# A four-layer graph network on one chip: new queue orders in the last stages, and idle matmuls ahead of the first two recurrent steps

## The chip, the cores and the metric

The kernel runs on all 8 cores of one Trainium2 chip. The cores form two dies, 0 to 3 and 4 to 7, and do not talk to each other: 16 graphs are split two to a core. The metric is the device time of the slowest core in microseconds. Before the change it is 139.96 us, the median of three runs (139.89 to 139.99).

## What is computed

Each graph has 512 nodes with 128 features and a weighted 512x512 adjacency. Four layers follow each other, each closed by adding its input and a layer norm:

```
x = layernorm(x + L0(x, adj))   # degree-normalised aggregation, linear, relu
x = layernorm(x + L1(x, adj))   # 4 rounds: adj^T (h w), then a GRU cell on (m, h)
x = layernorm(x + L2(x, adj))   # attention: masked softmax of leaky_relu(e_s + e_r), times x W
x = layernorm(x + L3(x, adj))   # degree-normalised aggregation, linear, bias
```

## The kernel before, in words

Each core holds its two graphs, called X and Y, whole in SBUF; a graph is four tiles of 128 nodes, and a "half" is two of them. Every engine has its own instruction list written out by hand, and semaphores tie the lists together. Each engine works strictly in the order of its list, so the order of calls at the end of each engine's block is what the change edits. DVE is VectorE, ACT is ScalarE, POOL is GpSimd, PE is TensorE, SP issues the transfers.

**Steps.** The GRU layer is eight steps, `step(0)` to `step(7)`, that alternate between X and Y: step 0 is round 0 of X, step 1 round 0 of Y, step 2 round 1 of X. On PE a step is 12 matmuls into bank `b_u` (adjacency times state, in three parts of two-part numbers), 18 more into `b_hn`, `b_r`, `b_z`, `b_xn`, and four transposes of the next state into `b_t` (`turn`). `step(0)` waits for `hn_hi`, `hn_lo` of X and for the copies `agg_y` of layer 0. `step(1)` waits for `hn_hi`, `hn_lo` of Y, which DVE and ACT make from the normalised `x1` of Y; `turn(1)` on PE transposes that same `x1`. Between step 0 and `turn(1)` PE also has eight tiny matmuls (`first_times_wa`) and the product of two weight matrices (`fold`).

**Attention.** Per graph: PE broadcasts the sender term to all rows (`att_bcast`, bank `b_hn` or `b_z`), DVE adds it to the mask and takes the row maximum of each tile (`att_max`, one per tile, followed per half by `att_minus_max` and `att_minus_leaky`), ACT applies the leaky slope (`att_logits`) and the exponential with its row sum (`att_exp`), DVE takes the reciprocal of the sum (`att_inverse`), POOL multiplies the features by it (`att_weight`, tile `xs`), and PE aggregates (`att_agg`), which waits tile by tile for `xs`. `attention_terms` on DVE makes the sender and receiver terms; for Y it waits for `inverse_std` on POOL (a power, tile `rstd`), which waits for the second half of `post_res(Y)` on DVE. Then follow `agg_copy`, `att_lin`, `att_moments`, `inverse_std("att")` on POOL and `att_norm` on DVE, whose output is again called `xs`.

**Layer 3.** PE aggregates (`l3_agg`, per half of the source tiles), ACT copies the two halves of the result (`agg_copy("l3")`), PE multiplies by the weights (`l3_lin`), DVE adds the input (`l3_moments`, first instruction at L963) and takes the moments, POOL the power, and ACT (`l3_norm(X)`, `l3_norm(Y, 0)`) or DVE (`l3_norm(Y, 1)`) normalises; SP then stores.

**Idle matmuls.** The kernel already has `keep_warm(4, s)`: four matmuls whose result nobody reads, in PE's waits of the attention layer.

Of the kernel before, what the change touches and what calls it, by code (L numbers as in the profile page):

```python
# [24 lines left out]
P = 128  # L25
# [6 lines left out]
X, Y = 0, 1  # L32
# [4 lines left out]
def gnn_kernel(nc, x_in, adj_in, mask_in, k0_in, w1t_in, wiht_in, whht_in, bih_in, bhh_in,  # L37
# [10 lines left out]
    with ExitStack() as ctx:  # L48
# [135 lines left out]
        def half(h):  # L184
            return range(h * HT, (h + 1) * HT)
# [45 lines left out]
        def _(pe):  # L231
# [16 lines left out]
            def fold(layer):  # L248

                pe.wait_ge(fold_loaded, 16 * 2)  # L250
                if layer == 0:

                    pe.wait_ge(relu_ready[X], NT)
                elif layer == 1:

                    pe.wait_ge(relu_ready[Y], NT)
                else:
                    pe.wait_ge(wg_lo_ready, layer)
                nc.tensor.matmul(fold_banks[layer][:, 0:G], w1t[:, layer, :], wiht[:, layer, :],
                                 start=True, stop=True).then_inc(folded, 1)  # L260
# [20 lines left out]
            def first_times_wa(s):  # L281
                pe.wait_ge(hT_ready, s + 1)
                if s == X:
                    pe.wait_ge(relu_ready[Y], HT)
                    pe.wait_ge(wa_ready, 2)
                else:
                    pe.wait_ge(x1wa_ready, 1)
                times_wa(b_lin, s).then_inc(x1wa_done, 1)
# [38 lines left out]
            def l0_lin(s):  # L327
                pe.wait_ge(k0_loaded, 16)
                if s == Y:

                    pe.wait_ge(at_act[Y], ACT_TILES[Y])
                for h in HALVES:
                    linear("l0", s, h, k0, True)

            def turn(q):

                layer, s = graph_of(q)
                if layer == 0:
                    pe.wait_ge(x1_ready[s], 2)
                else:  # L340
                    pe.wait_ge(h_ready, q - 1)
                for t in range(NT):
                    src = x1[s][:, t, :] if layer == 0 else hT[s][:, cols(t)]
                    last = nc.tensor.transpose(b_t[:, cols(t)], src, ident[:])  # L344
                last.then_inc(t_done, 1)
# [8 lines left out]
            def step(q, after_u=(), after_h=(), after_r=(), last=()):  # L354
# [58 lines left out]
                for piece in last:  # L413
                    piece()

            def keep_warm(n, s):

                pe.wait_ge(var_ready["gru"][s], 2)
                for _ in range(n):
                    nc.tensor.matmul(agg_banks["att"][s][0][:], wh_hi[:, 0, 0:P], hT_hi[Y][:], start=True, stop=True)  # L420
# [54 lines left out]
            def l3_agg(s, ks):  # L475
                aggregate("l3", s, ks, xs[s], at[s], lambda t: (xs3_ready[s], t // HT + 1))

            def l3_lin(s):

                pe.wait_ge(xs3_ready[s], 2)  # L480
                for h in HALVES:
                    linear("l3", s, h, w3, True)
# [7 lines left out]
            l0_agg(Y)  # L490
            attention_vectors()
            turn(0)
            step(0, after_u=[lambda: l0_lin(Y), centred_vectors],
                 last=[lambda: first_times_wa(X), lambda: fold(1), lambda: turn(1)])
            step(1, after_h=[lambda: turn(2)], last=[lambda: first_times_wa(Y), lambda: fold(2)])
            step(2, after_h=[lambda: turn(3)], last=[lambda: fold(3), lambda: turn_diagonal(X)])
            step(3, after_h=[lambda: turn(4)], last=[lambda: turn_diagonal(Y)])
# [18 lines left out]
            att_lin(Y)  # L516
            l3_agg(X, (1,))
            l3_agg(X, half(1))
            l3_lin(X)
            l3_agg(Y, half(0))  # L520
            l3_agg(Y, half(1))
            l3_lin(Y)

# [2 lines left out]
        def _(act):  # L526
# [168 lines left out]
            agg_copy("att", Y, 1)  # L695
            agg_copy("l3", X, 0)
            agg_copy("l3", X, 1)
            l3_norm(X, 0)
            l3_norm(X, 1)
            agg_copy("l3", Y, 0)  # L700
            agg_copy("l3", Y, 1)
            l3_norm(Y, 0)


# [1 line left out]
        def _(dve):  # L706
# [308 lines left out]
            def att_maxima(s, h):  # L1015
                for t in half(h):
                    att_max(s, t)
                att_minus_max(s, h)
                att_minus_leaky(s, h)

            att_maxima(X, 0)
            post_res(Y, 0)
            att_inverse(X, 0)
            post_res(Y, 1)
            att_inverse(X, 1)
            state_times_wa(Y)
            sum_times_wa(Y)
            att_maxima(X, 1)
            attention_terms(Y)
            att_maxima(Y, 0)  # L1030
            att_inverse(X, 2)
            att_inverse(X, 3)
            att_maxima(Y, 1)
            att_agg_copy(X, 0)
            att_inverse(Y, 0)
            att_agg_copy(X, 1)
            att_inverse(Y, 1)
            att_moments(X, 0)
            att_moments(X, 1)
            att_inverse(Y, 2)  # L1040
            att_norm(X, 0)
            att_inverse(Y, 3)
            att_norm(X, 1)
            l3_biased(X, 0)
            l3_biased(X, 1)
# [17 lines left out]
        def _(pool):  # L1063
# [101 lines left out]
            att_weight(X, 0)  # L1165
            att_weight(X, 1)
            inverse_std("gru", Y, 1)
            norm_state(Y, 0)
            att_weight(X, 2)
            att_weight(X, 3)  # L1170
            norm_state(Y, 1)
            att_weight(Y, 0)
            att_weight(Y, 1)
            inverse_std("att", X, 0)
            inverse_std("att", X, 1)
            att_weight(Y, 2)
            att_weight(Y, 3)
            inverse_std("att", Y, 0)
            inverse_std("att", Y, 1)
            for s in GRAPHS:  # L1180
# [48 lines left out]
```

## Time and profile before

The profiled execution took 138.73 us; its slowest core has a span of 137.0 us from first to last instruction, so 1.73 us lie around the span.

| | |
|---|---|
| median of the runs | 139.96 us |
| profiled execution, slowest core | 138.73 us |
| span of that core | 137.0 us |
| spans of the eight cores | 134.0 to 137.0 us |
| PE busy | 113.3 us, 83% |
| DVE busy | 96.9 us, 71% |
| ACT busy | 73.6 us, 54% |
| POOL busy | 55.2 us, 40% |

Busy shares are a mean over stages. The GRU steps are one long stretch in which PE does not pause; ahead of them, and in the attention and last layers, all engines wait for each other. The page also gives the granted TensorE clock: 1.00 is 2.4 GHz and 0.50 is 1.2 GHz. In a timeline, the column in brackets is the time that the engine stood idle before the row, and what released it. Consecutive matmuls overlap: the distance from start to start is what one of them costs, not its duration.

### The profile page before, as it was taken

How to read it: one execution, taken by the hardware profiler on the slowest of the kernel's cores; microseconds unless marked ns; L12 is line 12 of the kernel's file. 1: busy time of each engine (PE TensorE's matmuls, PEld its weight loads, DVE VectorE, ACT ScalarE, POOL GpSimd, SP SyncE). 2: the span in 40 equal slices, each digit the busy share in tenths (PEclk: the TensorE clock that was granted, in tenths of full speed). 3: DMA queues.
4: the chain of work that ended last, by engine and by line, in shares of the span. 5: the costliest groups of instructions: out<-in, count | busy, mean ns of one | idle time of the engine just before them, and what ended most of it. 6: DMA issues, size and time to landing. Idle time of an engine off the chain costs nothing.

```text
span 137.0 us, 1772 instructions; the slowest of 8 cores (134.0 to 137.0 us)
## 1 busy us (share of the span) xinstructions
PE 113.3 (83%) x540; PEld 92.0 (67%) x540; DVE 96.9 (71%) x278; ACT 73.6 (54%) x151; POOL 55.2 (40%) x75
## 2 busy tenths in 40 slices
PE   0557979399949999999999999999997859799530
PEld 0447868278817887878788888888875558698320
DVE  0229699705979798897584958577999787669371
ACT  3448698536444544775747574663435895211602
POOL 3134574370886203304708130300694665342221
PEclk9999999959995999999999999999999999999995
DMA  3999970000000000000000000000000000000112
GB/s 96 150 362 214 319 242 22 0 0 2 5 0 0 0 0 5 0 0 0 0 0 0 2 0 5 0 0 0 0 2 0 5 0 0 0 0 0 36 43 77
DMA packets 3753, 5.43 MB, mean 40 GB/s; under 512 B 928, under 2 KB 2080, under 8 KB 3744
## 3 DMA queue, kind: packets, MB, share of 16 engines
q1 hardware_dynamic: 3744, 5.33, 13.9%
q8 instruction: 4, 0.07, 0.2%
q14 instruction: 5, 0.04, 0.1%
HBM read 4.80 MB, written 0.52 MB: 39 GB/s over the span
## 4 chain that ended last, share of the span: by engine, by line
PE 54%; DVE 23%; DMA 7%; issue 4%; SPq 3%; ACT 3%; POOL 2%; POOLq 1%; DVEq 0%
PE b_u L350 7%; DMA a_raw_y<-in_adj 7%; PE b_u L351 6%; PE b_u L352 6%; SPq L207 3%; PE b_r L351 3%; PE b_r L352 3%; PE b_r L350 3%; PE b_t L344 2%; DVE stats_x L721 2%; PE b_z L351 2%; PE b_z L350 2%; PE b_z L352 2%; PE b_agg L300 2%; DVE xs_y L783 2%
## 5 line engine op out<-in xcount | busy, mean ns | idle before, releaser
L1099 POOL TENSOR_TENSOR rstd_x<-ve_x,exps 128x2 f32<-128x2 f32 x8 | 6.2, 769 | 15.8 <-DVE ve_x L729 11.4
L1099 POOL TENSOR_TENSOR rstd_y<-ve_y,exps 128x2 f32<-128x2 f32 x8 | 5.7, 716 | 15.4 <-DVE ve_y L729 6.2
L613 ACT ACTIVATE uT_hi<-b_u 128x512 fp32r<-128x512 f32 x8 | 4.8, 600 | 13.2 <-PE b_u L352 13.2
L826 DVE TENSOR_TENSOR uT_lo<-b_u,uT_hi 128x512 fp32r<-128x512 f32 x8 | 5.5, 691 | 7.6 <-ACT uT_hi L613 7.6
L1132 POOL TENSOR_TENSOR hT_lo_y<-hT_y,hT_hi_y 128x512 fp32r<-128x512 f32 x4 | 5.1, 1286 | 13.3 <-ACT hT_hi_y L568 12.6
L1132 POOL TENSOR_TENSOR hT_lo_x<-hT_x,hT_hi_x 128x512 fp32r<-128x512 f32 x4 | 5.2, 1289 | 11.7 <-ACT hT_hi_x L568 9.1
L626 ACT ACTIVATE rg<-b_r,half_b 128x512 f32<-128x512 f32 x8 | 5.5, 688 | 8.1 <-PE b_r L352 8.1
L837 DVE SCALAR_TENSOR_TENSOR rg<-rg,hb 128x512 f32<-128x512 f32 x8 | 6.6, 821 | 3.4 <-ACT rg L626 3.4
L350 PE MATMUL b_u<-a_hi_x,hn_hi_x 128*128 128x512 f32 x16 | 7.4, 463 | 0.9 <-ACT agg_y L551 0.9
L631 ACT ACTIVATE zg<-b_z,half_b 128x512 f32<-128x512 f32 x8 | 5.5, 689 | 4.7 <-PE b_z L352 4.7
L350 PE MATMUL b_u<-a_hi_y,hn_hi_y 128*128 128x512 f32 x16 | 7.0, 439 | 1.1 <-issue 1.1
L1124 POOL TENSOR_TENSOR wh_lo<-whht,wh_hi 128x384 fp32r<-128x384 f32 x4 | 4.3, 1069 | 8.9 <-ACT wh_hi L543 8.9
L636 ACT ACTIVATE ng<-rg,bih 128x512 f32<-128x512 f32 x8 | 5.8, 724 | 2.7 <-DVE rg L842 2.5
L853 DVE SCALAR_TENSOR_TENSOR ng<-zg,ng 128x512 f32<-128x512 f32 x8 | 6.3, 791 | 1.0 <-ACT ng L636 0.8
L351 PE MATMUL b_u<-a_lo_y,hn_hi_y 128*128 128x512 f32 x16 | 7.0, 436 | 0.0
L352 PE MATMUL b_u<-a_hi_y,hn_lo_y 128*128 128x512 f32 x16 | 6.9, 430 | 0.0
L351 PE MATMUL b_u<-a_lo_x,hn_hi_x 128*128 128x512 f32 x16 | 6.9, 429 | 0.0
L352 PE MATMUL b_u<-a_hi_x,hn_lo_x 128*128 128x512 f32 x16 | 6.9, 428 | 0.0
L753 DVE CUSTOM_DVE_ANT_0 picked<-a_raw_x,ident 128x128 f32<-128x128 f32 x4 | 1.2, 294 | 7.2 <-DMA a_raw_x<-in_adj 7.2
L842 DVE TENSOR_TENSOR rg<-b_xn,rg 128x512 f32<-128x512 f32 x8 | 5.5, 690 | 0.2
L622 ACT ACTIVATE hb<-b_hn,bhh 128x512 f32<-128x512 f32 x8 | 5.5, 682 | 0.2
L1119 POOL TENSOR_TENSOR a_lo_y<-a_raw_y,a_hi_y 128x512 fp32r<-128x512 f32 x4 | 5.5, 1401 | 0.0
(349 smaller groups left out, 383.2 us busy)
## 6 DMA issues: line engine op xcount, KB each, us to landing
a_raw_x<-in_adj SPq DMA_DIRECT2D x4, 256.0 KB, 5.2
a_raw_y<-in_adj SPq DMA_DIRECT2D x4, 256.0 KB, 7.6
wiht<-in_wiht SPq DMA_DIRECT2D x1, 768.0 KB, 10.9
whht<-in_whht SPq DMA_DIRECT2D x1, 768.0 KB, 10.2
x_x<-in_x SPq DMA_DIRECT2D x1, 256.0 KB, 6.9
x_y<-in_x SPq DMA_DIRECT2D x1, 256.0 KB, 9.3
w1t<-in_w1t SPq DMA_DIRECT2D x1, 256.0 KB, 8.8
out<-xo_x SPq DMA_DIRECT2D x2, 128.0 KB, 1.7
```

Of the source, the lines that this page charges most:

```text
L350: nc.tensor.matmul(bank[:], w_hi, m_hi, start=start, stop=False)
L351: nc.tensor.matmul(bank[:], w_hi, m_lo, start=False, stop=False)
L352: return nc.tensor.matmul(bank[:], w_lo, m_hi, start=False, stop=stop)
L622: nc.scalar.activation(hb[:], b_hn[:], ACT.Identity, bias=bhh[:, layer, 2:3], scale=0.5)
L626: nc.scalar.activation(rg[:], b_r[:], ACT.Tanh, bias=half_b[:, layer, 0:1], scale=0.25)\
L631: nc.scalar.activation(zg[:], b_z[:], ACT.Tanh, bias=half_b[:, layer, 1:2], scale=0.25)\
L636: nc.scalar.activation(ng[:], rg[:], ACT.Tanh, bias=bih[:, layer, 2:3], scale=0.5)\
L826: nc.vector.tensor_tensor(uT_lo[:], b_u[:], uT_hi[:].bitcast(F32), ALU.subtract)\
L837: m = tick(nc.vector.scalar_tensor_tensor(rg[:], rg[:], 1.0, hb[:], ALU.add, ALU.mult))
L853: w = tick(nc.vector.scalar_tensor_tensor(ng[:], zg[:], 1.0, ng[:], ALU.subtract, ALU.mult))
L1099: nc.gpsimd.tensor_tensor(rstd[s][:, ts], ve[s][:, ts], exps[:, NT:NT + HT], ALU.pow)\
L1132: nc.gpsimd.tensor_tensor(hT_lo[s][:], hT[s][:], hT_hi[s][:].bitcast(F32), ALU.subtract)\
```

## The change

Four matmuls without a reader go ahead of `step(0)`, ten ahead of `turn(1)`, and four more behind it. On PE the first half of Y's aggregation of layer 3 goes ahead of X's linear. On ACT both copies of Y's aggregate go ahead of X's last normalisation. On DVE X's third and fourth maximum and X's reciprocals move forward past Y's residuals and maxima, Y's first reciprocals move back behind X's second copy, Y's last two ahead of X's second moments. On POOL the third weight of X goes ahead of the first state of Y, and the last two weights of Y go ahead of the second power of X.

```diff
+            def keep_warm_early(n, spare_bank):
+
+                pe.wait_ge(wh_hi_ready, 1)
+                for _ in range(n):
+                    nc.tensor.matmul(spare_bank[:, 0:G], wh_hi[:, 0, 0:P], wh_hi[:, 0, :], start=True, stop=True)
...
             turn(0)
+            keep_warm_early(4, b_hn)
             step(0, after_u=[lambda: l0_lin(Y), centred_vectors],
-                 last=[lambda: first_times_wa(X), lambda: fold(1), lambda: turn(1)])
+                 last=[lambda: first_times_wa(X), lambda: fold(1), lambda: keep_warm_early(10, b_u), lambda: turn(1),
+                       lambda: keep_warm_early(4, b_u)])
...
             l3_agg(X, half(1))
+            l3_agg(Y, half(0))
             l3_lin(X)
-            l3_agg(Y, half(0))
             l3_agg(Y, half(1))
...
+            agg_copy("l3", Y, 0)
+            agg_copy("l3", Y, 1)
             l3_norm(X, 0)
             l3_norm(X, 1)
-            agg_copy("l3", Y, 0)
-            agg_copy("l3", Y, 1)
...
             att_maxima(X, 0)
+            att_max(X, 2)
             post_res(Y, 0)
             att_inverse(X, 0)
+            att_max(X, 3)
+            att_minus_max(X, 1)
+            att_minus_leaky(X, 1)
+            att_inverse(X, 1)
             post_res(Y, 1)
-            att_inverse(X, 1)
             state_times_wa(Y)
             sum_times_wa(Y)
-            att_maxima(X, 1)
+            att_inverse(X, 2)
             attention_terms(Y)
+            att_inverse(X, 3)
             att_maxima(Y, 0)
-            att_inverse(X, 2)
-            att_inverse(X, 3)
             att_maxima(Y, 1)
             att_agg_copy(X, 0)
+            att_agg_copy(X, 1)
             att_inverse(Y, 0)
-            att_agg_copy(X, 1)
             att_inverse(Y, 1)
             att_moments(X, 0)
+            att_inverse(Y, 2)
+            att_inverse(Y, 3)
             att_moments(X, 1)
-            att_inverse(Y, 2)
             att_norm(X, 0)
-            att_inverse(Y, 3)
...
+            att_weight(X, 2)
             norm_state(Y, 0)
-            att_weight(X, 2)
             att_weight(X, 3)
...
             inverse_std("att", X, 0)
-            inverse_std("att", X, 1)
             att_weight(Y, 2)
             att_weight(Y, 3)
+            inverse_std("att", X, 1)
```

PE's list around step 0's last instructions and the first of step 1, as a difference. `b_lin<-wa_c` are the eight tiny matmuls, `b_agg<-wiht,w1t` is the fold, `b_t<-ident,x_y` is `turn(1)`, and L420 are the new matmuls:

```order
 L278 MATMUL b_lin<-wa_c,hT_x 128x2 x4
 L259 MATMUL b_agg<-wiht,w1t 128x384
+L420 MATMUL b_u<-wh_hi 128x384 x10
 L344 MATMUL b_t<-ident,x_y 128x128 x4
+L420 MATMUL b_u<-wh_hi 128x384 x4
 L350 MATMUL b_u<-a_hi_y,hn_hi_y 128x512
```

Ten new instructions stand between the fold and the transposes of Y, four between these and step 1; the same four-fold block into `b_hn` stands between `turn(0)` and step 0.

PE's list in layer 3, as a difference. `b_agg`, `b_lin` take X's aggregate, `b_r`, `b_xn` Y's, and `b_t`, `b_u<-w,agg_x` is X's linear:

```order
 L300 MATMUL b_agg<-at_x,xs_x 128x256 x2
 L300 MATMUL b_lin<-at_x,xs_x 128x256 x2
+L300 MATMUL b_r<-at_y,xs_y 128x256 x2
+L300 MATMUL b_xn<-at_y,xs_y 128x256 x2
 L315 MATMUL b_t<-w,agg_x 128x128 x2
 L315 MATMUL b_u<-w,agg_x 128x128 x2
-L300 MATMUL b_r<-at_y,xs_y 128x256 x2
-L300 MATMUL b_xn<-at_y,xs_y 128x256 x2
```

X's linear now stands behind four matmuls that need the first half of Y's normalised features.

POOL's list in the attention layer before. `rstd` is a power, `xs<-x,rden` a weight, `x_y<-y_y` the state of Y:

```order
L1113 TENSOR_SCALAR x_y<-y_y,moments_y,rstd_y 128x128 x2
L1106 TENSOR_TENSOR xs_y<-x_y,rden_y 128x128 x2
L1099 TENSOR_TENSOR rstd_x<-ve_x,exps 128x2 x2
L1106 TENSOR_TENSOR xs_y<-x_y,rden_y 128x128 x2
L1099 TENSOR_TENSOR rstd_y<-ve_y,exps 128x2 x2
```

And after:

```order
L1124 TENSOR_SCALAR x_y<-y_y,moments_y,rstd_y 128x128 x2
L1117 TENSOR_TENSOR xs_y<-x_y,rden_y 128x128 x2
L1110 TENSOR_TENSOR rstd_x<-ve_x,exps 128x2
L1117 TENSOR_TENSOR xs_y<-x_y,rden_y 128x128 x2
L1110 TENSOR_TENSOR rstd_x<-ve_x,exps 128x2
```

Y's third and fourth weight stood behind both powers of X and now stand behind one. On DVE the two reciprocals that they read stand, in the same way, ahead of X's second moments and no longer behind them.

## Rows read from the trace of the kernel before

**Rows 1.** Spans of the cores: first to last instruction, mean granted clock.

```profile
core 1: 135.7 us, clock 0.977
core 5: 137.0 us, clock 0.962
```

**Rows 2.** Stretches, core 5: length; busy PE, PEld, DVE, ACT, POOL; clock; DMA; GB/s.

```profile
24.00:27.70 3.70, 1.45 (x9) 1.06 (x9) 2.75 (x7) 2.24 (x7) 1.10 (x3) 1.00 0.00 0
27.70:31.10 3.40, 3.40 (x10) 2.63 (x9) 0.00 (x0) 1.01 (x2) 2.51 (x2) 0.50 0.00 0
...
41.40:44.70 3.30, 3.30 (x9) 2.53 (x9) 3.27 (x4) 1.58 (x4) 2.25 (x2) 0.50 0.00 0
...
98.00:113.00 15.00, 11.92 (x64) 9.21 (x64) 13.29 (x54) 10.29 (x22) 10.77 (x15) 1.00 0.01 2
```

**Rows 3.** The same view of core 1.

```profile
27.70:31.10 3.40, 3.40 (x21) 2.93 (x20) 0.32 (x3) 2.05 (x6) 2.54 (x2) 1.00 0.00 0
41.00:44.00 3.00, 3.00 (x8) 2.34 (x7) 2.96 (x4) 1.05 (x4) 1.40 (x2) 0.50 0.00 0
```

**Rows 4.** Timeline of PE on core 5, steps 0 and 1: start, us, instruction, [idle before].

```profile
27.02 0.48 PE L350 MATMUL b_u<-a_hi_x,hn_hi_x 128*128 128x512 f32 x1 [0.89 <-ACT agg_y L551]
...
31.44 0.61 PE L315 MATMUL b_lin<-k,agg_y 128*128 128x128 f32 x4
...
39.45 0.66 PE L344 MATMUL b_t<-ident,x_y 128*128 128x128 f32 x4 [1.00 <-DVE x_y L742]
41.19 0.61 PE L350 MATMUL b_u<-a_hi_y,hn_hi_y 128*128 128x512 f32 x1 [1.08 <-issue]
...
45.61 0.39 PE L350 MATMUL b_hn<-hT_hi_y,wh_hi 128*128 128x512 f32 x1
```

**Rows 5.** The same on core 1, step 0.

```profile
27.36 0.47 PE L350 MATMUL b_u<-a_hi_x,hn_hi_x 128*128 128x512 f32 x1 [0.88 <-ACT agg_y L551]
...
30.20 0.60 PE L315 MATMUL b_lin<-k,agg_y 128*128 128x128 f32 x4
```

**Rows 6.** Timeline of DVE on core 5 ahead of step 1.

```profile
35.41 0.60 DVE L742 TENSOR_SCALAR x_y<-y_y,moments_y,rstd_y 128x128 f32<-128x128 f32 x2
...
36.88 2.51 DVE L742 TENSOR_SCALAR x_y<-y_y,moments_y,rstd_y 128x128 f32<-128x128 f32 x2
40.09 0.99 DVE L820 SCALAR_TENSOR_TENSOR hn_lo_y<-x_y,hn_hi_y 128x512 fp32r<-128x512 f32 x1 [0.70 <-ACT hn_hi_y L557]
```

**Rows 7.** Timeline of DVE on core 5, attention and layer 3.

```profile
107.73 0.34 DVE L896 TENSOR_TENSOR ecol_y<-ecol_y,rstd_y 128x8 f32<-128x8 f32 x1
...
122.50 0.73 DVE L742 TENSOR_SCALAR xs_y<-b_z,moments_y,rstd_y 128x128 f32<-128x128 f32 x2
...
127.81 0.22 DVE L972 SCALAR_TENSOR_TENSOR shift_x<-moments_x,rstd_x 128x2 f32<-128x2 f32 x2
130.78 0.43 DVE L963 TENSOR_TENSOR y_y<-b_z,x3b_y 128x256 f32<-128x256 f32 x1 [2.74 <-PE b_z L315]
```

**Rows 8.** Timeline of PE on core 5, attention and layer 3.

```profile
117.37 0.70 PE L300 MATMUL b_r<-att_y,xs_y 128*128 128x256 f32 x2 [0.79 <-POOL xs_y L1106]
...
123.55 0.61 PE L315 MATMUL b_t<-w,agg_x 128*128 128x128 f32 x4
...
124.74 1.03 PE L300 MATMUL b_r<-at_y,xs_y 128*128 128x256 f32 x4
125.60 1.03 PE L300 MATMUL b_xn<-at_y,xs_y 128*128 128x256 f32 x4
...
130.06 0.68 PE L315 MATMUL b_z<-w,agg_y 128*128 128x128 f32 x4 [1.70 <-ACT agg_y L551]
```

**Rows 9.** Timeline of ACT on core 5, same stretch.

```profile
114.73 0.19 ACT L651 ACTIVATION_READ_ACCUMULATOR att_y<-att_y,nmx_y 128x1 f32 x1
...
128.00 1.65 ACT L600 ACTIVATE xo_x<-y_x,shift_x,rstd_x 128x128 f32<-128x128 f32 x4 [3.87 <-DVE shift_x L972]
```

**Rows 10.** Timeline of POOL on core 5, attention.

```profile
115.44 1.52 POOL L1099 TENSOR_TENSOR rstd_x<-ve_x,exps 128x2 f32<-128x2 f32 x2 [1.32 <-DVE ve_x L932]
```

## The prediction

> **What bounds the kernel now.** I read the spans of the cores first, then the granted clock by stretches, then the timelines of PE and DVE where PE waits. The slowest core is core 5 with 137.0 us, and core 1 has 135.7 us at a higher mean clock [rows 1]. The reader should see in the stretches that core 5's clock is at 0.50 (1.2 GHz) from 27.7 to 31.1 and again from 41.4 to 44.7 us [rows 2], which is the first part of step 0 and of step 1. Ahead of the first, PE was busy for 1.45 of 3.70 us; ahead of the second it stood idle for 1.00 us before `turn(1)` and 1.08 us before step 1 [rows 2, 4]. Core 1 keeps 1.00 through step 0 and has only the low stretch in step 1, 0.50 from 41 to 44 us [rows 3]. The clock by stretches on the other cores reads the same way: core 3 has both, the remaining five only the one in step 1. Between the steps PE does not pause, so time won ahead of step 2 should move everything behind it. In the last stage DVE stands idle for 2.74 us until Y's linear arrives, and that linear waits 1.70 us for ACT's copy of Y's aggregate, which is queued behind X's normalisation, 1.65 us from 128.00 [rows 7 to 9]. Before that, PE waits 0.79 us at 117.37 for Y's third weighted tile [rows 8].
>
> **The clock, steps 0 and 1.** The twelve `b_u` matmuls of step 0 take 31.44 - 27.02 = 4.42 us on core 5 and 30.20 - 27.36 = 2.84 us on core 1 [rows 4, 5]. A low stretch so costs 1.58 us. Step 1's twelve take 45.61 - 41.19 = 4.42 us [rows 4], the same price. If the new matmuls keep the clock up, core 5 wins 1.6 us in step 0 and 1.6 us in step 1, core 1 only the latter. What speaks for it: from 98 to 113 us PE is busy for 11.92 of 15.00 us with idle matmuls in its waits, and the clock stays at 1.00 [rows 2]. With the four new ones PE's busy time ahead of step 0 goes from 1.45 to about 2.1 of 3.70 us; that is a smaller share than the 0.79 of that stretch, and the reason why I keep a chance for a fall.
>
> **What the new matmuls cost.** The trace has none of 384 columns. 512 columns cost 2.84/12 = 0.237 us from start to start [rows 5]; by columns 384 would cost 0.178 us. I take 0.18, bounds 0.178 and 0.237. Four ahead of step 0 are 0.7 to 0.95 us in a gap of 0.89 us [rows 4]: nothing, at worst 0.1 us. Ten ahead of `turn(1)` are 1.8 to 2.4 us in a gap of 1.00 us plus some 0.25 us in which the fold's end overlaps the next start: `turn(1)` is 0.55 us late, at worst 1.1. That is hidden: step 1 waits for `hn_lo_y`, which DVE makes from 40.09 to 41.08 us [rows 6], while `turn(1)` ends at 40.11 us [rows 4], so 0.97 us are free. Behind `turn(1)` four more, 0.7 to 0.95 us, fill the wait of 1.08 us: 40.11 + 0.55 + 0.7, less the 0.2 us of overlap, is 41.16 us against 41.19. I book 0.1 us, bounds 0 and 0.8. Queued behind the late `turn(1)` are ACT's copies `hT_hi`, `hT` and POOL's `hT_lo` of Y; step 1 reads these only after its twelve `b_u` matmuls, 2.8 us later, about 1 us after they are there. A second effect: DVE's work of step 0 (`hT_x`, `wg_lo`, `uT_lo`) shifts by 1.6 us and not by 3.1, but `turn(2)`, which needs `hT_x`, comes only after six more matmuls, some 1.4 us into the gates. I find it just in time and book nothing; worst 0.3 us.
>
> **Layer 3.** Y's copies no longer wait for X's normalisation, so the wait of 1.70 us on PE goes; but what is late next is DVE: after `shift_x`, which ends at 128.03 us, it can start Y's moments at once and not at 130.78, so 2.75 us are there to win [rows 7]. On condition that X's linear, now behind `l3_agg(Y, half(0))`, starts no later than at 123.55 us as today. These eight matmul records cost 2 x (125.60 - 124.74) = 1.72 us [rows 8]. So PE must reach the end of X's aggregation 1.7 us earlier, and Y's first normalised half, ready today at 122.50 + 0.73 = 123.23 us [rows 7], must be there by 121.8.
>
> **Attention.** Both hang on PE's start of Y's third and fourth tile at 117.37 us. Today the exponential of the fourth tile is done at 114.92 us [rows 9], but the weights wait behind both powers of X, 115.44 to 116.96 us [rows 10]. Now they wait for one. Price of the move: `attention_terms(Y)` comes later, since X's maxima stand ahead of the residuals whose power it needs. The maxima used to run beside that power, which takes 1.52/2 = 0.76 us [rows 10]; now nothing but two tiny sums and a reciprocal, about half of it, hides it. I estimate a start at 108.1 and not at 107.73 us [rows 7], so Y's maxima and exponentials come 0.3 to 0.4 us later: the fourth exponential at 115.25 us. From the end of POOL's queue today, 116.96 us, to PE's start at 117.37 is 0.41 us [rows 8, 10]; so a tile's weight costs 0.4. With X's first power of 0.76 us between, POOL ends the third weight at 115.6 and the fourth at 116.0 us. PE is through with Y's first two tiles 0.79 us before 117.37 [rows 8], and 0.8 us earlier again by my estimate, because X's last two weights no longer wait for the reciprocals behind Y's maxima, so that X's aggregation is done when DVE leaves these maxima and its copies can follow at once. It starts the third tile at 115.65 us, 1.7 us earlier than today; the estimated 0.8 is the soft part, bounds 0 and 1.0. From there PE's list has no wait: X's aggregation ends at 121.8 us, Y's first half of features is ready at 121.4 (its linear also 1.8 us earlier), so `l3_agg(Y, half(0))` runs to 123.5 and X's linear starts at 123.5, as today. The end moves by the DVE idle time alone: 2.75 us. X's second moments wait on DVE for Y's last exponential, 0.6 us, and X's third and fourth tile are needed only at 119 us: cover enough.
>
> The extra POOL work beside DVE has one more risk. The pair of `x_y` at 36.88 us took 2.51 us on DVE while POOL ran `a_lo_y`, the same form at 35.41 took 0.60 us [rows 6]. The Trainium skill (SBUF — State Buffer, SBUF: two separate sides) says that VectorE and GpSimd share one port pair as an exclusive lock, taken for a whole instruction by whichever starts first, if DVE reads two SBUF inputs or uses a two-port mode. The trace agrees, 2.51 against 0.60 us. By that rule `attention_terms(Y)`, two SBUF inputs, may sit out X's third weight, which now falls there; by the row alone, 0.34 us [rows 7], it does so today behind another POOL operation. I keep 0.3 us either way.
>
> **The sum.** Core 5: 137.0 - 1.6 - 1.6 + 0.1 - 2.75 = 131.15 us. Core 1: 135.7 - 1.6 + 0.1 - 2.75 = 131.5 us; the other cores lie under it. The slowest span is then 131.5, 5.5 us less than now. The profiled execution would take 138.73 - 5.5 = 133.2 us. The runs shown are 1.23 us above that execution, so their median becomes 139.96 - 5.5 = 134.5 us.
>
> **The rivals.**
> - *X's linear comes late.* If Y's weights gain nothing (one wait on DVE too many, say the reciprocals behind the exponentials), `l3_agg(Y, half(0))` starts at 123.55 and X's linear 1.72 us later. The tail gains 2.75 - 1.72 = 1.0 us, in all 3.8: 136.2 us. For it: the walk through four queues has an error of half a microsecond. Against: the wait of 0.79 us is in the trace [rows 8], and half of what is asked for.
> - *The clock still falls on one core.* Which cores fall ahead of step 0 differs, so it depends on how the stretch lies to the work, and one core of eight is enough. One low stretch kept on the slowest core: 134.5 + 1.2 to 1.6 = 136.0 us. Both stretches kept in the worst core: 3.1 us less won, and `turn(1)` late besides, 137.7 us. For it: only four matmuls stand ahead of step 0. Against: 98 to 113 us [rows 2].
> - *Slower than before.* X's linear is queued behind work that needs Y's features. If these come d later than today, DVE's moments of X start at 123.23 + d + 1.72 + 0.65 and no longer at 124.20, and the end moves by d - 1.35 us; with 2.8 us won in the steps it decides the sign from d = 4.1 us on. At d = 5 the time is 140.8 us. Nothing in the rows makes Y's chain 4 us longer.
> - *The matmuls cost more than their gaps* (0.237 us each): 0.8 us late in step 1 with the clock kept, 135.3 us.
>
> **Chances.** Forecast 134.5 us (133.8 to 135.5, the fourth rival in it): 0.60. X's linear late: 0.16. Clock falls: 0.18. Slower: 0.03. Better than forecast, when the runs' slow core is one that has both falls: 0.03. The range 133.5 to 137.0 us leaves the worst clock case and the slower one out. A measurement of this kernel can tell 0.2% from no change: faster 0.95, same 0.02, slower 0.03.
>
> **What would show it.** The clock at 1.00 from 24 to 98 us on all cores, twelve `b_u` matmuls in 2.8 us in steps 0 and 1, and step 1 beginning 1.5 us earlier on a core that fell in step 0. DVE without idle time between `shift_x` and Y's moments; X's linear at its old distance behind step 7. Wrong, if PE waits ahead of `l3_agg(Y, half(0))`, if a stretch at 0.50 remains before step 2, or if idle time of DVE turns up at the reciprocals for more than 1 us.

## The result, and the profile after

The change makes the kernel faster: 135.3 us in the median of four runs (135.01 to 135.86), against 139.98 us for the kernel before beside it, a ratio of 0.973 with a 95% interval of 0.966 to 0.980. In a later comparison, where the same kernel ran again, it was 134.91 against 138.75 us, a ratio of 0.974 (0.969 to 0.979). The forecast was 134.5 us. The medians in this document are of all runs and the ratios of the runs in the chip's fast state alone, so with few runs, as for the orders alone (two of four fast), the two need not match.

The profiled execution of the changed kernel took 135.36 us. This is the span of its slowest core, to be read against [rows 1]; the fastest has 130.6 us:

```profile
core 1: 133.6 us, clock 0.965
```

The slowest span was 137.0 and is 133.6 us, where 131.5 was forecast. From the profile page after, the busy shares and the head of the chain that ended last:

```profile
PE 114.2 (85%) x558; PEld 93.6 (70%) x558; DVE 95.5 (71%) x278; ACT 73.9 (55%) x151; POOL 56.1 (42%) x75
...
PE 65%; DVE 17%; DMA 7%; issue 3%; SPq 2%; POOL 2%; POOLq 1%; ACT 0%; DVEq 0%
```

The chain before was PE 54%, DVE 23%, ACT 3%: ACT has left it, and PE carries more of it.

The stretches of core 1 after, to be read against [rows 2, 3] (length; busy time of PE, PEld, DVE, ACT, POOL with counts; granted clock; DMA share; GB/s):

```profile
24.00:27.70 3.70, 3.49 (x21) 3.07 (x19) 2.81 (x10) 2.69 (x6) 2.41 (x3) 1.00 0.00 0
...
31.10:45.00 13.90, 13.90 (x76) 11.85 (x75) 11.18 (x23) 7.58 (x17) 9.67 (x8) 1.00 0.00 1
45.00:98.00 53.00, 53.00 (x255) 42.90 (x254) 41.76 (x68) 31.32 (x54) 16.26 (x16) 1.00 0.00 1
```

No stretch at 0.50 is left between 24 and 113 us, on this core or any other, and PE is busy without a gap from 31.1 to 98 us. The 3.49 us of the first line are not the work of the four new matmuls: `turn(0)` starts at 27.27 us here, behind a wait of only 0.21 us, so the stretch holds PE's work of layer 0. PE's timeline of core 1 in steps 0 and 1, to be read against [rows 4, 5]:

```profile
27.27 0.66 PE L344 MATMUL b_t<-ident,x_x 128*128 128x128 f32 x4 [0.21 <-DVE x_x L750]
27.69 0.95 PE L420 MATMUL b_hn<-wh_hi 128*128 128x384 f32 x4
28.82 0.47 PE L350 MATMUL b_u<-a_hi_x,hn_hi_x 128*128 128x512 f32 x1 [0.18 <-issue]
...
31.66 0.60 PE L315 MATMUL b_lin<-k,agg_y 128*128 128x128 f32 x4
...
38.22 2.20 PE L420 MATMUL b_u<-wh_hi 128*128 128x384 f32 x10
40.25 0.60 PE L344 MATMUL b_t<-ident,x_y 128*128 128x128 f32 x4
40.61 0.96 PE L420 MATMUL b_u<-wh_hi 128*128 128x384 f32 x4
41.45 0.47 PE L350 MATMUL b_u<-a_hi_y,hn_hi_y 128*128 128x512 f32 x1
...
44.27 0.39 PE L350 MATMUL b_hn<-hT_hi_y,wh_hi 128*128 128x512 f32 x1
...
54.70 0.60 PE L344 MATMUL b_t<-ident,hT_y 128*128 128x128 f32 x4
```

The twelve `b_u` matmuls take 31.66 - 28.82 = 2.84 us in step 0 and 44.27 - 41.45 = 2.82 us in step 1, where they took 4.42 us with the clock at 0.50 for most of them. The waits of 1.00 and 1.08 us are filled, and that of 0.89 us ahead of step 0 is 0.18 us. The ten idle matmuls take 40.25 - 38.22 = 2.03 us, so 0.203 us each.

The ends of the attention layer and of layer 3 on the same core, first PE, then DVE (against [rows 7, 8]):

```profile
114.39 0.59 PE L300 MATMUL b_xn<-att_y,xs_y 128*128 128x256 f32 x2
114.98 0.70 PE L300 MATMUL b_r<-att_y,xs_y 128*128 128x256 f32 x2
...
121.16 1.03 PE L300 MATMUL b_r<-at_y,xs_y 128*128 128x256 f32 x4
...
122.88 0.61 PE L315 MATMUL b_t<-w,agg_x 128*128 128x128 f32 x4
...
125.50 0.61 PE L315 MATMUL b_z<-w,agg_y 128*128 128x128 f32 x4
```

```profile
99.38 0.69 DVE L866 SCALAR_TENSOR_TENSOR hT_y<-qz,ng 128x512 f32<-128x512 f32 x1
...
107.08 0.29 DVE L904 TENSOR_TENSOR ecol_y<-ecol_y,rstd_y 128x8 f32<-128x8 f32 x1 [0.52 <-POOL rstd_y L1110]
...
111.43 0.42 DVE L952 COPY agg_x<-b_agg 128x256 f32<-128x256 f32 x1
...
123.53 0.42 DVE L971 TENSOR_TENSOR y_x<-b_t,x3b_x 128x256 f32<-128x256 f32 x1 [1.87 <-PE b_t L315]
...
127.29 0.42 DVE L971 TENSOR_TENSOR y_y<-b_z,x3b_y 128x256 f32<-128x256 f32 x1
```

Ahead of Y's moments, the DVE operation at 127.29 us, DVE is not idle any more, and the wait of 0.79 us on PE ahead of Y's third tile is gone. But DVE now waits 1.87 us for X's linear ahead of X's moments (123.53), where it had no idle time before. The same places on core 5 before, first PE, then DVE:

```profile
25.48 0.66 PE L344 MATMUL b_t<-ident,x_x 128*128 128x128 f32 x4 [1.37 <-DVE x_x L742]
...
55.95 0.60 PE L344 MATMUL b_t<-ident,hT_y 128*128 128x128 f32 x4
...
115.99 0.59 PE L300 MATMUL b_xn<-att_y,xs_y 128*128 128x256 f32 x2
```

```profile
100.60 0.69 DVE L858 SCALAR_TENSOR_TENSOR hT_y<-qz,ng 128x512 f32<-128x512 f32 x1
...
112.71 0.42 DVE L944 COPY agg_x<-b_agg 128x256 f32<-128x256 f32 x1 [0.48 <-PE b_agg L300]
...
124.20 0.42 DVE L963 TENSOR_TENSOR y_x<-b_t,x3b_x 128x256 f32<-128x256 f32 x1
```

The last state (`hT_y`) starts at 99.38 us after and at 100.60 us before, so a time of core 1 after plus 1.22 us stands against the rows of before.

For a comparison that does not depend on when a core starts, I cut the span at four instructions: S, the start of `turn(0)`; T, the start of `turn(3)`; H, the last `hT_y` on DVE; then DVE's first operations on the moments of X and of Y in layer 3. Behind the latter 6.2 to 6.5 us remain on most cores, and 7.05 us at most. The stretch T to H is 44.63 to 44.69 us on every core of every kernel. On core 1 after, S to T is 54.70 - 27.27 = 27.43 us; on core 5 before it is 55.95 - 25.48 = 30.47 us.

| kernel | S to T | H to X's moments | X's to Y's moments | H to Y's moments |
|---|---|---|---|---|
| before | 28.9 on six cores, 30.45 on two | 23.59 | 6.58 | 30.17 |
| after | 27.4 on all eight | 24.15 | 3.76 | 27.91 |

So a core gains 1.46 us in the steps if it had one low stretch and 3.03 us if it had two, and every core gains 2.26 us in the tail.

### The profile page after: what moved, and what is told of

Same layout as the page of the kernel before. It is cut to its first block, busy times and chain, and to the rows that moved or that the text cites. A ratio compares the mean times of both kernels' runs of the same rounds, so it can differ in the third digit from the quotient of the medians.

```text
span 133.6 us, 1808 instructions; the slowest of 8 cores (130.6 to 133.6 us)
## 1 busy us (share of the span) xinstructions
PE 114.2 (85%) x558; PEld 93.6 (70%) x558; DVE 95.5 (71%) x278; ACT 73.9 (55%) x151; POOL 56.1 (42%) x75
## 4 chain that ended last, share of the span: by engine, by line
PE 65%; DVE 17%; DMA 7%; issue 3%; SPq 2%; POOL 2%; POOLq 1%; ACT 0%; DVEq 0%
DMA a_raw_y<-in_adj 7%; PE b_u L350 6%; PE b_u L352 6%; PE b_u L351 5%; PE b_agg L300 4%; PE b_t L344 3%; PE b_r L351 3%; PE b_r L352 3%; PE b_r L350 3%; PE b_z L351 2%; PE b_z L350 2%; PE b_z L352 2%; PE b_r L300 2%; DVE stats_x L729 2%; PE b_xn L300 2%
## 5 line engine op out<-in xcount | busy, mean ns | idle before, releaser
L1110 POOL TENSOR_TENSOR rstd_x<-ve_x,exps 128x2 f32<-128x2 f32 x8 | 6.2, 769 | 16.0 <-DVE ve_x L737 10.4
L1143 POOL TENSOR_TENSOR hT_lo_y<-hT_y,hT_hi_y 128x512 fp32r<-128x512 f32 x4 | 5.5, 1378 | 13.2 <-ACT hT_hi_y L576 11.9
L350 PE MATMUL b_u<-a_hi_x,hn_hi_x 128*128 128x512 f32 x16 | 6.7, 418 | 0.2 <-issue 0.2
L350 PE MATMUL b_u<-a_hi_y,hn_hi_y 128*128 128x512 f32 x16 | 6.4, 400 | 0.0
L352 PE MATMUL b_u<-a_hi_x,hn_lo_x 128*128 128x512 f32 x16 | 6.3, 394 | 0.0
L352 PE MATMUL b_u<-a_hi_y,hn_lo_y 128*128 128x512 f32 x16 | 6.3, 394 | 0.0
L351 PE MATMUL b_u<-a_lo_x,hn_hi_x 128*128 128x512 f32 x16 | 6.3, 392 | 0.0
L351 PE MATMUL b_u<-a_lo_y,hn_hi_y 128*128 128x512 f32 x16 | 6.2, 390 | 0.0
L300 PE MATMUL b_agg<-at_x,xs_x 128*128 128x256 f32 x16 | 5.7, 480 | 0.0
```

Of the source, the lines that this page charges most:

```text
L300: last = nc.tensor.matmul(agg_banks[kind][s][h][:, 0:HN], lhs[:, t, :], rhs[:, t, h * HN:(h + 1) * HN], start=(t == 0), stop=(t == NT - 1))
L350: nc.tensor.matmul(bank[:], w_hi, m_hi, start=start, stop=False)
L351: nc.tensor.matmul(bank[:], w_hi, m_lo, start=False, stop=False)
L352: return nc.tensor.matmul(bank[:], w_lo, m_hi, start=False, stop=stop)
L1110: nc.gpsimd.tensor_tensor(rstd[s][:, ts], ve[s][:, ts], exps[:, NT:NT + HT], ALU.pow)\
L1143: nc.gpsimd.tensor_tensor(hT_lo[s][:], hT[s][:], hT_hi[s][:].bitcast(F32), ALU.subtract)\
```

## The experiments

The first four separate the idle matmuls from the orders and ran on one chip, with the kernel before at 139.4 us.

**The idle matmuls alone.** Before, plus all 18 matmuls:

```
+            keep_warm_early(4, b_hn)
-                 last=[lambda: first_times_wa(X), lambda: fold(1), lambda: turn(1)])
+                 last=[lambda: first_times_wa(X), lambda: fold(1), lambda: keep_warm_early(10, b_u), lambda: turn(1),
+                       lambda: keep_warm_early(4, b_u)])
```

> The kernel before with only the 18 idle matmuls added (4 ahead of step 0, 10 ahead of turn(1), 4 behind it), all queue orders of the last stages as before. Clock theory: no stretch at 0.50 between 24 and 125 us on any core, and from turn(0) to turn(3) 27.4 us on every core, where the kernel before has 28.9 on a core with one low stretch and 30.5 on one with two; behind turn(3) nothing changes. Time 2.0 to 3.1 us under the kernel before, 137.4 us. Rival, the steps gain nothing by themselves and all 4.7 us are in the last stages: time within 0.4 us of the kernel before, since turn(1) comes 0.6 us later.

Measured: 137.56 us, ratio 0.988 (0.981 to 0.995). S to T is 27.4 us on all cores, the tail 30.17 us as before.

**The orders alone.** After, without those lines.

> The changed kernel without the idle matmuls: only the queue orders of the last stages. Clock theory: the stretches at 0.50 are back, one ahead of or in step 1 on each core and one in step 0 on some; the stretch from the end of step 7 to the end is 2.1 to 2.3 us shorter than before, as in the changed kernel. Time 2.1 to 2.3 us under the kernel before, 137.8 us. Rival, the last stages win only because the steps are faster: gain under 1 us.

Measured: 139.11 us, ratio 0.989 (0.980 to 0.999). The tail is 27.91 us on every core, as in the changed kernel; S to T is 28.85 us, and 30.4 us on cores 3 and 6. In these distances the two halves of the change add up: each alone gives what it gives in the changed kernel. The ratios agree with that within their intervals (0.988 times 0.989 is 0.977, and the whole has 0.973). PE on core 3 of this kernel shows the low clock in both steps:

```profile
26.16 0.66 PE L344 MATMUL b_t<-ident,x_x 128*128 128x128 f32 x4 [1.73 <-DVE x_x L742]
27.71 0.47 PE L350 MATMUL b_u<-a_hi_x,hn_hi_x 128*128 128x512 f32 x1 [0.89 <-ACT agg_y L551]
...
28.83 0.63 PE L350 MATMUL b_u<-a_hi_x,hn_hi_x 128*128 128x512 f32 x1
...
40.14 0.66 PE L344 MATMUL b_t<-ident,x_y 128*128 128x128 f32 x4 [1.00 <-DVE x_y L742]
41.88 0.77 PE L350 MATMUL b_u<-a_hi_y,hn_hi_y 128*128 128x512 f32 x1 [1.08 <-issue]
```

A `b_u` matmul lasts 0.63 us there and not 0.39. The second fall has idle times of 1.00 and 1.08 us ahead of it, within 0.01 us the same on every core of this kernel; the first has 1.73 and 0.89 us ahead of it, and the 1.73 differs from core to core.

**One place at a time.** Before, plus only the four matmuls ahead of step 0, and before, plus only the fourteen around `turn(1)`:

```
+            keep_warm_early(4, b_hn)
```

> The kernel before with only the four idle matmuls ahead of step 0. Clock theory: no core is low in step 0, every core still is in step 1; turn(0) to turn(3) 28.9 us on all cores. Time 0 to 1.6 us under the kernel before, as much as its slowest core had both stretches; 139.0 us. Rival, four are too few: a core with both stretches remains, time as before.

```
+                 last=[lambda: first_times_wa(X), lambda: fold(1), lambda: keep_warm_early(10, b_u), lambda: turn(1),
+                       lambda: keep_warm_early(4, b_u)])
```

> The kernel before with only the ten and four idle matmuls around turn(1). Clock theory: no core is low in step 1, some are in step 0; turn(0) to turn(3) 27.4 us, or 29.0 on cores that are low in step 0. Time 1.5 us under the kernel before, 138.5 us. Rival, the gain of 1.5 us needs both groups, because a core that is low in step 0 reaches step 1 at another moment: less than 1 us.

Measured: the four alone 139.03 us, ratio 0.998 (0.994 to 1.003), not to be told from before; the fourteen alone 137.28 us, ratio 0.984 (0.980 to 0.989). With the four alone no core fell in step 0 and seven fell in step 1. Core 1 did not fall and ran without any idle matmul around `turn(1)`: its S to T is 27.25 us, so the fourteen cost 0.17 us. With the fourteen alone no core fell in either step.

**The tail, part by part.** These ran on a second chip, with the kernel before at 139.72 us. The first puts X's linear back ahead of `l3_agg(Y, half(0))` in the changed kernel:

```
-            l3_agg(Y, half(0))
             l3_lin(X)
+            l3_agg(Y, half(0))
```

> The changed kernel with one line moved back: on PE X's linear of layer 3 ahead of the first half of Y's aggregation again. Distances on one core, in us: changed kernel, from hT_y (last of step 7) to the first moments of X 24.15, from there to the first moments of Y 3.76. Theory, this line costs time: X's moments start 1.7 earlier, at 22.4, DVE's idle time ahead of them goes, and Y's moments are then set by PE's list: together 27.1 and not 27.91. Time 0.8 under the changed kernel. Rival, the line is worth having because it fills PE's wait for ACT's copy of X: together 28.1, 0.2 over the changed kernel.

Measured: 134.94 us, ratio 0.968 (0.963 to 0.974). DVE, core 3:

```profile
98.26 0.69 DVE L866 SCALAR_TENSOR_TENSOR hT_y<-qz,ng 128x512 f32<-128x512 f32 x1
...
120.68 0.42 DVE L971 TENSOR_TENSOR y_x<-b_t,x3b_x 128x256 f32<-128x256 f32 x1
...
125.32 0.42 DVE L971 TENSOR_TENSOR y_y<-b_z,x3b_y 128x256 f32<-128x256 f32 x1 [0.80 <-PE b_z L315]
```

From H to Y's moments it is 27.06 us, 0.85 less than in the changed kernel, though DVE now idles 0.80 us for Y's linear. X's moments are done while PE works on Y, and the swap on PE gives that away: by this distance it costs 0.85 us. The ratios alone, 0.968 here against 0.973 and 0.974, have intervals that overlap.

**ACT's order back.** After, with ACT's copies of Y behind X's normalisation again:

```
-            agg_copy("l3", Y, 0)
-            agg_copy("l3", Y, 1)
             l3_norm(X, 0)
             l3_norm(X, 1)
+            agg_copy("l3", Y, 0)
+            agg_copy("l3", Y, 1)
```

> The changed kernel with ACT's order moved back: Y's copies behind X's last normalisation. Theory, ACT's queue is what closes DVE's wait of 2.74: DVE waits again, from the first moments of X to those of Y 6.6 and not 3.76, time 2.8 over the changed kernel. Rival, the wait goes through the earlier aggregation of Y: below 5.0.

Measured: 138.09 us, ratio 0.991 (0.988 to 0.995). H to Y's moments is 24.15 + 6.58 = 30.73 us on three cores, 0.56 longer than before, and on five cores another 0.5 longer. PE on core 2, one of these five, and the stretch in which its clock is low (columns as in [rows 2]):

```profile
128.81 1.19 PE L315 MATMUL b_z<-w,agg_y 128*128 128x128 f32 x4 [3.72 <-ACT agg_y L559]
129.79 1.06 PE L315 MATMUL b_hn<-w,agg_y 128*128 128x128 f32 x4
```

```profile
127.30:130.70 3.40, 1.89 (x8) 1.78 (x8) 0.63 (x2) 1.63 (x5) 0.00 (x0) 0.50 0.22 77
```

The two groups of Y's linear take 1.19 and 1.06 us, where the group takes 0.61 us in the rows after: the clock fell to 0.50 at 127.3 us, while PE waited 3.72 us for ACT's copy. On the other three cores it was still at 1.00 when the linear ran. PE's swap and the attention orders together, without ACT's new order, are a loss of 0.56 us. ACT's order is worth 30.73 - 27.91 = 2.82 us here and so more than by itself (below).

**The attention orders back.** After, with the orders of before on DVE and POOL: the reciprocals and powers, X's third maximum and X's second weight pair, as in the two last pieces of the diff shown with the change, reversed.

> The changed kernel with DVE's and POOL's orders in the attention layer moved back; PE's and ACT's orders of layer 3 and the idle matmuls stay. Theory, the attention orders win 1.17 at PE's third tile of Y and all of it reaches the end: from hT_y to X's first moments 25.3 and not 24.15, time 1.2 over the changed kernel. Rival, they win nothing that ends up in the time, since DVE waits anyway: 24.15.

Measured: 136.11 us, ratio 0.977 (0.971 to 0.982). H to X's moments is 25.31 us, to Y's 29.07, on seven cores (0.2 less on core 2). On PE, core 4, the wait for Y's third tile is back:

```profile
115.86 0.70 PE L300 MATMUL b_r<-att_y,xs_y 128*128 128x256 f32 x2 [0.79 <-POOL xs_y L1114]
```

These orders are worth 1.16 us.

**ACT's order alone.** Before, plus only the move on ACT.

> The kernel before with only ACT's order changed: Y's copies of layer 3 ahead of X's last normalisation. Theory, most of the tail's gain is this one: hT_y to X's first moments stays 23.59, from there to Y's moments 4.64 (PE's list sets it, as in the variant with X's linear first) and not 6.58; 1.9 us under the kernel before. Rival, it needs the orders of PE and of the attention layer: over 5.6.

This one and the next three ran on a third chip, with the kernel before at 138.75 us. Measured: 136.77 us, ratio 0.986 (0.982 to 0.990). From X's to Y's moments it is 4.64 us, H to Y's moments 28.23: 1.94 us less than before. On core 0, PE:

```profile
123.60 0.61 PE L315 MATMUL b_t<-w,agg_x 128*128 128x128 f32 x4
...
128.24 0.61 PE L315 MATMUL b_z<-w,agg_y 128*128 128x128 f32 x4
```

With this the tail can be walked from before to after, one order at a time: ACT's order -1.94, the attention orders -1.17 (this kernel to the one with X's linear first), PE's swap +0.85, together -2.26 us. By the other path, the swap comes ahead of the attention orders: -1.94 + 0.84 - 1.16 = -2.26. Each path has to end at -2.26, since its steps are differences between neighbours. What the runs add is that the swap and the attention orders cost the same on both paths, once ACT's order is in place. Without it the prices are others: ACT's order alone is worth 1.94 us, and 2.82 us when it comes last.

**Twice the idle matmuls.** After, with 20 and not 10 ahead of `turn(1)`:

```
-                 ..., lambda: keep_warm_early(10, b_u), lambda: turn(1),
+                 ..., lambda: keep_warm_early(20, b_u), lambda: turn(1),
```

> The changed kernel with 20 and not 10 idle matmuls ahead of turn(1). They cost 0.203 us each in the trace of the changed kernel (2.03 us for ten). Theory, the wait that hid the ten is used up, so the next ten are in the path whole: turn(0) to turn(3) 29.4 and not 27.42, time 2.0 over the changed kernel. Rival, step 1 has more cover, since it needs turn(1)'s result only behind its first twelve matmuls: 28.4 or less.

Measured: 135.83 us, ratio 0.981 (0.975 to 0.987). S to T is 28.93 us on seven cores, 1.52 more than after. PE on core 0:

```profile
25.83 0.66 PE L344 MATMUL b_t<-ident,x_x 128*128 128x128 f32 x4 [1.73 <-DVE x_x L750]
...
27.38 0.60 PE L350 MATMUL b_u<-a_hi_x,hn_hi_x 128*128 128x512 f32 x1 [0.18 <-issue]
...
28.62 0.63 PE L350 MATMUL b_u<-a_hi_x,hn_hi_x 128*128 128x512 f32 x1
...
38.34 3.93 PE L420 MATMUL b_u<-wh_hi 128*128 128x384 f32 x20
42.11 0.60 PE L344 MATMUL b_t<-ident,x_y 128*128 128x128 f32 x4
```

Twenty take 42.11 - 38.34 = 3.77 us, 1.74 more than ten, and 1.52 of it is on the path: the cover behind `turn(1)` is nearly used up with ten. The 28.93 us lie between the 29.4 of the theory and the 28.4 of the rival. The same rows show the one core that fell in step 0 although the four matmuls were there, behind a wait of 1.73 us.

**The four ahead of step 0, and a control.** After without the four, and after unchanged, on the same chip:

```
-            keep_warm_early(4, b_hn)
```

> The changed kernel without the four idle matmuls ahead of step 0. Theory, they are needed: some cores (so far 4 of 24 without them, none of 56 with them) show 0.50 in step 0 and 29.0 from turn(0) to turn(3); time 0 to 0.8 us over the changed kernel, as the slowest core is sometimes one of these. Rival, the falls in step 0 came by the way step 1's stretch lay, and these matmuls do nothing: none of 8 cores falls, time as the changed kernel.

> The changed kernel once more, so that the variants stand beside it on one chip. Distances as in its first profile: turn(0) to turn(3) 27.42, hT_y to X's first moments 24.15, to Y's 3.76. Time 135.3 us; the medians of the variants run before would then put it 0.8 over the one with X's linear first, 0.8 under the one with the old attention orders and 2.8 under the one with ACT's old order.

Measured: 135.27 us without the four, ratio 0.977 (0.972 to 0.982), and 134.91 us with them, ratio 0.974 (0.969 to 0.979). The intervals overlap, and in the profiled execution without the four no core fell: one execution of eight cores could not decide it. All the profiled executions together say more. I sorted their 112 cores by PE's wait ahead of `turn(0)` (1.73 us in the rows above, 0.21 in those of after); the border of 1.0 us is my choice.

| | wait under 1.0 us | wait of 1.00 to 1.74 us |
|---|---|---|
| without the four matmuls (5 kernels, 40 cores) | 0 of 34 fell in step 0 | 5 of 6 fell |
| with them (9 kernels, 72 cores) | 0 of 57 fell | 1 of 15 fell |

Core 4 of the kernel with X's linear first shows the same wait as the orders alone, and no fall:

```profile
26.51 0.66 PE L344 MATMUL b_t<-ident,x_x 128*128 128x128 f32 x4 [1.74 <-DVE x_x L750]
...
28.05 0.48 PE L350 MATMUL b_u<-a_hi_x,hn_hi_x 128*128 128x512 f32 x1 [0.19 <-issue]
28.37 0.39 PE L351 MATMUL b_u<-a_lo_x,hn_hi_x 128*128 128x512 f32 x1
```

So the four seem to do what they are for, on the few cores with a long wait. The table does not hold everything else fixed. In each of the six falls `turn(0)` began 11.3 to 11.9 us after the clock had last risen to 1.00. On eleven of the 15 cores with the four it began only 9.8 to 11.2 us after that, as on the one core without them that kept its clock (10.4 us). Where it began 11.3 us after or later, five of five cores fell without the four and one of four with them. That still speaks for the matmuls, on nine cores. They seldom decide the time, since such a core must also be the slowest of eight. The table was put together after the runs; no run was made to test it.

**A version drawn from these.** After, with PE's X linear first in layer 3 as well as in attention, 5 idle matmuls for 10, no `keep_warm(4, Y)`, Y's fourth maximum on DVE behind X's copies, and Y's last two reciprocals behind X's second moments (the lines of the first two are left out here):

```
-            keep_warm(4, Y)
...
-            att_lin_start(Y)
             att_lin(X)
+            att_lin_start(Y)
...
-            att_maxima(Y, 1)
+            att_max(Y, 2)
             att_agg_copy(X, 0)
             att_agg_copy(X, 1)
+            att_max(Y, 3)
+            att_minus_max(Y, 1)
+            att_minus_leaky(Y, 1)
...
+            att_moments(X, 1)
             att_inverse(Y, 2)
             att_inverse(Y, 3)
-            att_moments(X, 1)
```

> The changed kernel with (a) X's linear first as in the run before, (b) 5 and not 10 idle matmuls ahead of turn(1), (c) attention: X's linear on PE ahead of the start of Y's, its copies on DVE between Y's third and fourth maximum, the four idle matmuls ahead of X's third tile left out, Y's last two reciprocals behind X's moments. Expected: turn(0) to turn(3) 27.25 and not 27.42 from (b); hT_y to Y's first moments 26.6 and not 27.91, 0.8 from (a) and 0.5 from (c); 1.5 in all under the changed kernel. Rival, (c) moves nothing because PE waits for Y's weights: 27.1, as (a) alone; or the clock falls again where idle matmuls are gone: turn(0) to turn(3) 28.9 on some cores.

Measured: 134.41 us, ratio 0.965 (0.959 to 0.971), beside 134.94 us for X's linear first alone. S to T is 27.3 us on all eight cores of the profiled execution, so five idle matmuls kept the clock there too. On DVE, core 2, from 99.52 us (the last `hT_y`):

```profile
99.52 0.69 DVE L865 SCALAR_TENSOR_TENSOR hT_y<-qz,ng 128x512 f32<-128x512 f32 x1
...
126.12 0.42 DVE L970 TENSOR_TENSOR y_y<-b_z,x3b_y 128x256 f32<-128x256 f32 x1 [0.80 <-PE b_z L315]
```

H to Y's moments is 26.6 us, 1.3 less than in the changed kernel: 0.85 by X's linear first and 0.45 by the changes in attention, which no run took apart. By the distances this version is 1.4 us ahead of the changed kernel. The two were not timed on one chip: by their ratios, 0.965 (0.959 to 0.971) against 0.973 and 0.974, the intervals overlap.

## Where the prediction held and where it missed

**Steps 0 and 1 held.** Forecast were 1.6 us less on a core with one low stretch, 3.2 with two, and 0.1 us for the matmuls: 1.5 and 3.1 net. Measured are 1.46 and 3.03. The price of an idle matmul was taken as 0.18 and is 0.203 us, inside the bounds. `turn(1)` is later by 0.58 us (S to `turn(1)` 12.96 against 12.38 in the middle of the cores), forecast 0.55, and hardly any of it comes through: step 1 starts 41.45 - 27.27 = 14.18 us behind S, against 14.11 us on core 1 with the four alone. The four ahead of step 0 are free: from S to the first `b_u` it is 28.82 - 27.27 = 1.55 us with them, and 27.71 - 26.16 = 1.55 without.

**The condition on X's linear missed, and it was the soft term that failed.** The sum needed X's linear no later than as before. It starts at 122.88 + 1.22 = 124.10 us by the clock of [rows 8] against 123.55: 0.55 late. The step at fault is "It starts the third tile at 115.65 us, 1.7 us earlier than today". The start is 114.98 + 1.22 = 116.20 us, 1.17 earlier. The idle time of 0.79 us went whole. But PE's work on Y's first two tiles came only 0.38 us earlier (its last pair starts at 114.39 + 1.22 = 115.61 us, before at 115.99), not 0.8. The prediction's own two terms, 0.79 and 0.8, add up to a start at 115.8 us, a little behind its 115.65. The 0.8 fell short on DVE: X's copies do follow Y's maxima at once, but these maxima come half a microsecond later (108.11 + 1.22 = 109.33 us against 108.81), so the copies start at 111.43 + 1.22 = 112.65 us against 112.71. What set PE's start in the end was POOL:

```profile
113.84 0.72 POOL L1110 TENSOR_TENSOR rstd_x<-ve_x,exps 128x2 f32<-128x2 f32 x1 [0.75 <-DVE ve_x L940]
114.53 0.75 POOL L1117 TENSOR_TENSOR xs_y<-x_y,rden_y 128x128 f32<-128x128 f32 x2
```

X's first power stands ahead of Y's third weight and waits 0.75 us for DVE. It starts at 113.84 + 1.22 = 115.06 us, only 0.38 before its old time of [rows 10], and the weights come straight behind it. From the third tile on PE's list took 7.90 us to X's linear, the 6.18 of before and the 1.72 of `l3_agg(Y, half(0))`, as forecast.

**The tail gained 2.26 and not 2.75 us.** The 0.55 us come through whole (X's moments at 24.15 behind H, not 23.59), and from X's to Y's moments 2.82 us went. The mechanism was right: DVE's idle time ahead of Y's moments is gone. The late X linear of the first rival applied in part. Its extreme, no gain from Y's weights, is the kernel with the attention orders back: 1.10 us gained in the tail, where the rival had 1.0.

**PE's swap was taken as given and not priced by itself.** The prediction asked whether it could be made up for. It did not ask what it brings, and the answer is a loss of 0.85 us, which two of the gains pay. ACT's order alone removes 1.94 of the 2.74 us of idle time. What remains, 0.80 us, is PE reaching Y's linear, and the swap brings that forward not at all: it moves PE's work on X behind work on Y, and the sum of both stays.

**`attention_terms(Y)`** was forecast at 108.1 us and comes at 107.08 + 1.22 = 108.30; the operation takes 0.29 us, against 0.34 in [rows 7]. For X the same operation takes 0.15 us (at 98.59), and that for Y ends at 107.37 us, 0.02 behind POOL's weight of X that runs beside it, on all eight cores alike. So up to 0.14 us of the 0.29 may be a wait for that weight. The strong case stands as in [rows 6]; DVE on core 1 after, the first of these pairs by itself and the second beside POOL's `a_lo_y`:

```profile
35.63 0.59 DVE L750 TENSOR_SCALAR x_y<-y_y,moments_y,rstd_y 128x128 f32<-128x128 f32 x2
...
37.10 2.54 DVE L750 TENSOR_SCALAR x_y<-y_y,moments_y,rstd_y 128x128 f32<-128x128 f32 x2
```

What the Trainium skill (SBUF — State Buffer, SBUF: two separate sides) says of a lock between the two engines agrees with the 2.54 us, though the trace does not show in which mode DVE ran the pair. Where the prediction feared the lock, it cost 0.14 us at most.

**The level: the start was left out of the sum.** The forecast took the slowest core from one execution in which both cores with two falls started `turn(0)` at 25.5 us. In the other profiled executions that moment lies anywhere from 23.9 to 28 us, from core to core. After, it is 27.27 us on the slowest core. From core 1 before: 135.74 - 1.46 - 2.26 + 1.45 (later start, 27.27 against 25.82) + 0.1 (the end) = 133.6 us, the measured span. The step "Core 1: 135.7 - 1.6 + 0.1 - 2.75 = 131.5 us" so failed by 1.45 us of start, 0.49 of tail, and rounding. For the profiled executions the forecast was 133.2 us and 135.36 us were measured. That the median came within 0.8 us of its forecast is in part luck: the runs of before lay 1.2 us above their profiled execution, and those of after beside it.

A core with one low stretch and a late start can be the slowest, and it gains 1.46 + 2.26 = 3.7 us, not the 5.3 of a core with two. The two comparisons gave 4.7 and 3.8 us, between these; the forecast had 5.5. The mean clock of the slowest core speaks for this. In the profile of before it is 0.975 to 0.977 on the cores whose only low stretch before the end is the one in step 1, and 0.961 to 0.964 on all others. In 15 of the 43 runs of before that the ratios of the experiments rest on, the slowest core had 0.973 to 0.977, so one low stretch only. In the other 28 it had 0.952 to 0.966, and there a low stretch in step 0 can't be told from one ahead of `turn(0)`. So the mix of slowest cores is shown in part, and how much of the miss it explains stays open.

**The rivals.** "The clock still falls on one core" did not come about in the changed kernel, and did once in 72 cores with the four matmuls. "Slower than before" did not come about: PE does not wait ahead of `l3_agg(Y, half(0))` (121.16 us, no idle time), so Y's features were not late. "The matmuls cost more than their gaps" did not come about with ten, and does with 20, by 1.52 us.

## What to carry to other kernels

Sum the gain per core and ask which core ends last: a gain that only some cores have is worth its full size only if these are also the late ones, and one profiled execution does not tell how their starts scatter. When a change bundles a reorder on one engine with the reorder that pays for it, price each alone, and once more without the other: here ACT's order gave 1.9 us alone and 2.8 last, DVE's and POOL's 1.2, and PE's swap took 0.85 back. Here the fourteen idle matmuls cost 0.17 us while something else was later than PE; ten more, which outlasted it, put 1.52 of their 1.74 us on the path.

## What the runs showed of the hardware

The clock fell to 0.50 (1.2 GHz) after waits that look harmless in a list of idle times. In the four kernels without the idle matmuls around `turn(1)` it fell in step 1 on 31 of 32 cores: on 30 of them PE's waits were 0.99 or 1.00 and 1.05 to 1.09 us, with four transposes between, and on one 2.12 and 0.78 us. It did not fall on the 32nd, core 1 with the four alone, whose waits were 0.99 and 1.08 us: what else decides is open. Of the 37 low stretches in steps 0 and 1, 36 lasted 3.4 us; one, in step 1 on core 7 with the four alone, lasted 6.8 us and cost 2.6 us (S to T 29.83 against 27.25). A single wait late in the kernel, 3.72 us with nothing in it, brought the clock down before it ended on five of eight cores, and the next eight matmuls took nearly twice as long there.
